# Attention heads on one core: where the waits for split weights and probabilities stand

## The edit

On GpSimd the query weights are split first, with a semaphore of their own, and the key and value weights after them. TensorE waits for the query weights ahead of the first query part and no longer ahead of the group's third head, and for the normalised probabilities ahead of the first transpose and no longer ahead of the scores. In `attend_part` both products with the high part of the probabilities come first, after a wait for that part, and the product with the low part comes last, after a wait for the low part.

```diff
-    s_w1 = sem("c_qkv_weights_split")
+    s_wq = sem("c_q_weights_split")
+    s_w1 = sem("c_kv_weights_split")
...
-        def split_k(grp):
+        def split_q(grp):
             wait_alone(pool, s_w1raw, 48 * grp + 48, s_passed)
             wait_alone(pool, s_q, LEAD + grp * 4, s_passed)
-            split(grp, 0, wkh, wkl, wk_raw)
+            split(grp, 0, wqh, wql, wq_raw, s_wq)
+
+        def split_k(grp):
+            split(grp, 1, wkh, wkl, wk_raw)
 
         def split_v(grp):
-            split(grp, 1, wvh, wvl, wv_raw)
-
-        def split_q(grp):
-            split(grp, 2, wqh, wql, wq_raw, s_w1)
+            split(grp, 2, wvh, wvl, wv_raw, s_w1)
...
             if last is not None:
+                split_q(grp + 1)
                 split_k(grp + 1)
                 split_v(grp + 1)
-                split_q(grp + 1)
             normalize(n0 + 3, 1)
...
         def attend_part(n, i, h, bl):
             if i == 0:
                 pe.wait_ge(s_ol, LEAD + n)
+            pe.wait_ge(s_pth, n * TT + i + 1)
+            T.matmul(ps[:, 5, :], vh[bl][:, i, :], pTh[:, i, :], start=(i == 0), stop=False)
+            T.matmul(ps[:, 5, :], vl[bl][:, i, :], pTh[:, i, :], start=False, stop=False)
             pe.wait_ge(s_ptl[i % 2], LEAD + n * 2 + i // 2 + 1)
-            mm = three(ps[:, 5, :], vh[bl][:, i, :], vl[bl][:, i, :], pTh[:, i, :], pTl[:, i, :],
-                       i == 0, i == TT - 1)
+            mm = T.matmul(ps[:, 5, :], vh[bl][:, i, :], pTl[:, i, :], start=False, stop=(i == TT - 1))
...
             for u in range(4):
                 n, bl, h = n0 + u, u // 2, u % 2
-                pe.wait_ge(s_pn, n + 1)
...
-                if u == 2 and more_q:
-                    pe.wait_ge(s_w1, LEAD + grp + 2)
                 if h == 1 and more_s:
                     pe.wait_ge(s_kl, m0 + bl + 2)
                 for i in range(TT):
                     if more_s:
                         scores(n + 1, i, 1 - h, nbl)
+                    if i == 0:
+                        pe.wait_ge(s_pn, n + 1)
                     turn(n, i, h)
+                    if u == 2 and more_q and i == 0:
+                        pe.wait_ge(s_wq, grp + 2)
                     if h == 0 and more_q:
                         query_part(n + 2, i, h, 1 - bl)
...
-            pe.wait_ge(s_w1, LEAD + grp + 1)
+            pe.wait_ge(s_wq, grp + 1)
```

More of the change, by code:

```diff
@@ L618, in iteration @@
             if first_c:
-                split_k(0)
+                split_q(0)
             if main:
@@ L623, in iteration @@
             if first_c:
-                split_v(0)
+                split_k(0)
             slot(7)
             if first_c:
-                split_q(0)
+                split_v(0)
             if main:
```

## The program it belongs to

```python
q = (text_hidden @ Wq).reshape(B, T_text, N_HEADS, HEAD_DIM).transpose(0, 2, 1, 3)
k = (vision_tokens @ Wk).reshape(B, T_vis, N_KV_HEADS, HEAD_DIM).transpose(0, 2, 1, 3)
v = (vision_tokens @ Wv).reshape(B, T_vis, N_KV_HEADS, HEAD_DIM).transpose(0, 2, 1, 3)
k = jnp.repeat(k, GROUPS, axis=1)
v = jnp.repeat(v, GROUPS, axis=1)
scores = jnp.einsum('bhtd,bhsd->bhts', q, k) / scale
...
attn = jax.nn.softmax(scores, axis=-1)
...
out = jnp.einsum('bhts,bhsd->bhtd', attn, v)
out = out.transpose(0, 2, 1, 3).reshape(B, T_text, N_HEADS * HEAD_DIM)
return out @ Wo
```

## Where the time went without the edit

| | before |
|---|---|
| time, median of 3 runs | 1779.73 us (1775.76 to 1784.68) |
| time of the profiled execution | 1783.63 us |
| its span | 1782.0 us |
| TensorE (PE) busy | 1482.2 us, 83% |
| VectorE (DVE) busy | 1083.5 us, 61% |
| ScalarE (ACT) busy | 815.5 us, 46% |
| GpSimd (POOL) busy | 594.2 us, 33% |
| PE in 520 to 586 us of the trace (attention) | busy 64.50 of 66 us, granted clock 1.00 |
| first matmul of the three, output projection (waits ahead of it) | x256, mean 391 ns |
| second matmul of the three, output projection (no wait ahead) | x256, mean 390 ns |
| probsT_hi, probsT_lo (written per head and part) | 589 ns, 689 ns |

### Profiler output for the unedited kernel

The page is one execution under the profiler, slowest core; times in us unless marked ns, Lnnn a source line. Parts: engine busy times, 40 slices in busy tenths (PEclk is TensorE's granted clock), DMA queues, the critical chain, the costliest instruction groups (busy, mean ns, idle before and its releaser), DMA issues. The chain is left out here.

```text
span 1782.0 us, 24812 instructions
## 1 busy us (share of the span) xinstructions
PE 1482.2 (83%) x7598; PEld 1185.8 (67%) x7606; DVE 1083.5 (61%) x2182; ACT 815.5 (46%) x1527; POOL 594.2 (33%) x621
## 2 busy tenths in 40 slices
PE   1457787788999999999879999999999754999950
PEld 1235555566777877877767877787778534999950
DVE  6887876545566566665666666565656665555524
ACT  1435344455454544444445545454545352666630
POOL 1133433323333233333313233323332102445436
PEclk8569898999999999999989999999999976999985
DMA  4201000010000000010000000000000181333327
GB/s 165 95 24 36 24 12 0 1 56 30 18 29 12 29 18 29 12 54 20 30 12 19 12 29 18 29 12 18 29 12 1 63 315 36 118 106 111 112 94 248
DMA packets 60426, 93.10 MB, mean 52 GB/s; under 512 B 4176, under 2 KB 33360, under 8 KB 60384
## 3 DMA queue, kind: packets, MB, share of 16 engines
q1 hardware_dynamic: 54144, 72.14, 11.4%
q0 software_dynamic: 6240, 20.45, 3.8%
HBM read 72.12 MB, written 20.45 MB: 52 GB/s over the span
## 5 line engine op out<-in xcount | busy, mean ns | idle before, releaser
L644 POOL TENSOR_SCALAR probs<-probs,row_sum_inv 128x512 f32<-128x512 f32 x256 | 175.9, 694 | 483.2 <-DVE row_sum_inv L1352 483.2
L916 ACT ACTIVATE probsT_hi<-ps 128x512 fp32r<-128x512 f32 x256 | 150.6, 589 | 261.8 <-PE ps L1830 261.8
L1333 DVE CUSTOM_DVE_ANT_0 masked_scores<-ps,penalty 128x512 f32<-128x512 f32 x256 | 174.7, 683 | 48.7 <-PE ps L1671 31.8
L889 ACT ACTIVATE probs<-masked_scores,neg_max 128x512 f32<-128x512 f32 x256 | 184.6, 721 | 30.2 <-DVE neg_max L1333 29.9
L1364 DVE TENSOR_TENSOR probsT_lo<-ps,probsT_hi 128x512 fp32r<-128x512 f32 x256 | 176.4, 689 | 33.0 <-ACT probsT_hi L916 29.8
L1830 PE MATMUL ps<-ident,probs 128*128 128x128 f32 x1024 | 154.4, 274 | 1.6 <-DVE probsT_lo L1364 1.0
L1830 PEld LDWEIGHTS ps<-ident,probs 128*128 128x128 f32 x1024 | 128.3, 142 | 35.7 <-DVE probsT_lo L1364 1.4
L1380 DVE TENSOR_TENSOR oT_lo<-ps,oT_hi 128x512 fp32r<-128x512 f32 x64 | 44.2, 691 | 153.4 <-ACT oT_hi L928 153.4
L1394 DVE SCALAR_TENSOR_TENSOR x_tok<-ps,y_gate,x_tok 128x512 f32<-128x512 f32 x128 | 96.1, 751 | 63.8 <-PE ps L1671 62.0
L1669 PE MATMUL ps<-kT_hi,qT_hi 128*128 128x512 f32 x256 | 111.6, 436 | 23.4 <-POOL wq_lo L555 16.5
L1669 PE MATMUL ps<-probsT_hi,v_hi 128*128 128x512 f32 x256 | 111.6, 436 | 4.5 <-DVE probsT_lo L1364 1.9
(11 more groups left out here) (300 smaller groups left out, 3818.2 us busy)
## 6 DMA issues: line engine op xcount, KB each, us to landing
expert_rows<-expert_rows SPq DMA_DIRECT2D x46, 256.0 KB, 2.1
wq_raw<-in_L_xattn_Wq SPq DMA_DIRECT2D x16, 512.0 KB, 3.2
wo_raw<-in_L_xattn_Wo SPq DMA_DIRECT2D x16, 512.0 KB, 3.2
x_tok<-in_x SPq DMA_DIRECT2D x4, 1024.0 KB, 7.2
gate_up<-in_fside_BxS2xS SPq DMA_DIRECT2D x4, 1024.0 KB, 5.2
gate_raw<-in_L_ffn_gate_w SPq DMA_DIRECT2D x8, 512.0 KB, 7.8
up_raw<-in_L_ffn_up_w SPq DMA_DIRECT2D x8, 512.0 KB, 8.6
down_raw<-in_L_ffn_down_w SPq DMA_DIRECT2D x8, 512.0 KB, 8.2
```

What stands on the lines that cost most here:

```text
L644: ins = G.tensor_scalar(pr[h][:, i, :], pr[h][:, i, :], rinv[h][:, i:i + 1], 1.0, ALU.mult, ALU.mult)
L889: A.activation(pr[h][:, i, :], sm[i][:, :], ACT.Exp, bias=nbias[h][:, i:i + 1], scale=-1.0, accum_out=rsum[h][:, i:i + 1]).then_inc(s_exp[ ...
L916: A.activation(pTh[:, i, :], ps[:, 2 + i % 2, :], ACT.Copy).then_inc(s_pth, 1)
L1333: V.tensor_tensor_reduce(out=sm[i][:, :], in0=ps[:, i % 2, :], in1=pen[:, bl, :], scale=-SCALE, scalar=3.0e38, op0=ALU.add, op1=ALU.min, a ...
```

## Expected

The prediction took TensorE to bound the kernel in the attention stage, so that every pause of it counts. Its two terms gave 1779.7 - 18 - 11 = 1751 us, range 1742 to 1764.

## Timing with the edit

The kernel now needs 1.4% less time.

The changed kernel took 1756.39 us (median of 4 runs, 1755.35 to 1758.62), the kernel before 1781.95 us (median of 4, 1775.76 to 1784.68): a ratio of 0.9863, 95% interval 0.9833 to 0.9893, or 25.6 us less between the medians (their quotient alone is 0.9857, inside the interval).

What follows compares the result with a forecast made beforehand.

Steps and rivals of the forecast that it cites:

- The pause ahead of the third head: Attention, third head of each group: TensorE waits for split weights that its scores do not need; removing this gains 18 us.
- The waits counted for it: Weight loads idle 22.7 us over 14 waits at the third heads, of which 16.5 us show as TensorE idle.
- The pause at the last attend part: Every second head's last attend part waits for probsT_lo; two high-part products cover it, 29 times 0.4 us: 11 us.
- VectorE follows: VectorE, the next limit in attention, has work for some 20 us in the 29 us of two heads, so keeps up.
- The added wait is free: The new wait between high and low products in attend_part should cost nothing once satisfied: matmuls 391 ns against 390.
- The other side of the prediction: Each of 256 added waits exposes a 0.19 us weight load: 49 us added, near 1800 us; slower given 0.03.
- counted the reordering as free: Query weights split first moves 2.6 us of key and value splitting behind them, wanted only several us later: no cost.
- the predicted 29 us: The whole gain forecast in the attention stage: 18 us at the third heads and 11 us at the last attend parts.

## Review

### Why the prediction was right, and the one step that it lacked

The main cause of the outcome is that TensorE, which sets the pace of the attention, lost two kinds of pause that came back group by group: one at the third head in 14 of the 16 groups of four heads, and one at the last attend part of every second head, 32 times. A group shrank from 60.40 to 58.12 us, and the attention stage, from its first query product to its last output projection, from 1000.9 to 966.8 us.

*The pause ahead of the third head, sized at 18 us.* Right in its mechanism. TensorE waited for the last of six steps that split the next weights, in front of scores that read none of these weights. With the order of the splits and the waits changed and the attend products left as they were, each group was 1.42 us shorter and the stage 22.1 us. The term was some 2 to 4 us small: it was taken from the idle time, 1.18 us each, with a small addition for the restart, while the distance between starts (578.21 to 580.10 over two steps that usually take 0.46 us) gives 1.43 us each, 20 us over 14 groups. The other 2 us of the stage's 22.1 are not explained.

*The waits counted for it.* The prediction took 22.7 us in 14 waits of the weight loads as this pause. Between 500 and 1400 us only 13 groups have it, at 1.6 us each; the fourteenth wait, 1.9 us, stands at the start of the second pair of batches and is still there after the change. The sum does not suffer, as it went by TensorE's own 16.5 us, which are 14 true pauses over the whole stage.

*What brings this gain.* The prediction named both the new order of splits and the moved wait. Moving the two waits alone gave 1.23 of the 1.42 us per group, since the scores and transposes that now go ahead of the wait cover 1.05 us, and that kernel took 1762.90 us. With the splits reordered as well it took 1764.72 us, which is no gain: the 3.0 us that the new order brought in the stage were lost again in front of it, as told below. An order changed alone, with the waits left in place, was not tried.

*The pause at the last attend part, sized at 11 us.* Right, and again a little small. TensorE waited for the low part of the transposed probabilities in front of three products, two of which read only the high part. With these two put first and nothing else changed the kernel took 1768.15 us against 1781.88, a ratio of 0.9929, and the stage was 13.2 us shorter; each pause is 0.43 us (568.82 to 569.71 over two steps, less 0.46), and there are 32, not the 29 of the stretch that was looked at.

*VectorE follows.* It did. The prediction gave it 20 us of work in the 29 us of two heads; the 40.5 us of 66 in the kernel before make 18.5 us for two heads. At the third heads it starts on the scores late now, with 14 new waits of 0.3 us behind its own work on the output, and TensorE does not wait for it there.

*The added wait is free.* It was: starts stay 0.23 us apart across it, and the product behind it takes 397 ns as before. The other side of the prediction, exposed weight loads and 1800 us, did not come. The Trainium skill, page "TensorE: Matmul & The Clock Gate", section "Step-by-step: what each phase is for", says that TensorE pulls weight loads ahead of running matmuls. The traces agree: where nothing waits, a load starts 0.22 to 0.23 us ahead of its matmul. Behind the new wait it starts later, at 569.12 us for a matmul at 569.26, and the matmul is not late.

*The step that it lacked: a cost of splitting the query weights first.* The sum counted the reordering as free and took all of the stage's gain for the kernel's. But the first group's weights are split ahead of the attention, while VectorE normalises the second batch and TensorE waits for it. With the query weights (1.2 and 2.3 us) in the place of the key weights (0.6 and 0.7 us), the four normalising operations took 6.36 us and not 3.15, and TensorE's wait grew from 1.90 to 5.10 us: 3.2 us. With only the first group put back into the old order they took 3.15 us again, the first query started 4 us earlier, and the kernel took 1749.29 us against 1756.39.

So that the predicted 29 us and the measured 25.6 lie close is in part luck: the stage gave 34 us, more than was forecast, and 4.8 were lost in front of it, where the prediction did not look. Of these, 3.2 us are shown to come from the change.

*What stays open.* The rest of the loss in front of the stage, 1.6 us in the kernel after, goes with TensorE at half its clock behind that wait: its eight transposes took 1.82 us and not 1.09. But the same happened behind the short waits of 1.91 and 1.90 us in two other kernels (1.92 and 1.90 us), and not in the kernel before, so it can't be put down to the longer wait. One of these two, the kernel with only the two waits moved, has the same code there as the kernel before, so a difference between runs is likely, but not shown. The part behind the stage was 2.6 us longer in the trace of the kernel after, for no known reason. And putting the first group back is worth 7.1 us by the medians and 4.5 by the traces. The profiled execution of that kernel was the slowest of its five, 2.7 us over the median, which accounts for the difference between the two figures but not for the 7.1 us, of which the shorter normalising explains 3.2.

### What to carry to other kernels

On the engine that sets the pace, put a wait right ahead of the first instruction that reads what it waits for, and among products of one sum start with those whose operands land first: 0.43 us of operand latency vanished behind 0.46 us of products. Size such pauses by the distance between starts, not by the idle column, as matmuls overlap in the trace. And when work is reordered on an engine off the path, look at every place where the same helper runs: a prologue can put the long piece beside something that it slows. Here the waits moved and the attend products reordered, with every split left in its old order, would have kept nearly all of the gain: an estimate from the group lengths is 1.23 + 0.85 of the 2.28 us. That kernel was not run.

### What the runs showed of the hardware

Beside GpSimd, a plain VectorE operation with one tile as input, from and to SBUF, waits until GpSimd's operation has ended. Normalising one 128x512 tile took 0.54 us with GpSimd idle. Beside GpSimd it took 1.24, 1.26, 2.61 and 1.48 us, in step with GpSimd's 1.28, 1.22, 2.34 and 1.44 us, and each ended 0.3 us after GpSimd's operation. GpSimd lost a little too: its 1.22 us for wq_hi are 1.05 us in the later groups. The waiting shows as a longer duration of the VectorE instruction, not as idle time ahead of it.

The Trainium skill, page "SBUF — State Buffer", section "SBUF: two separate sides", says that VectorE and GpSimd share a pair of ports under an exclusive lock held for a whole instruction, so that the other one blocks in full; on VectorE's side it names operations in a mode that uses both ports, or with two inputs in SBUF. Which mode the normalising ran in no trace shows. Its durations agree with a lock: an even split of bandwidth would about double the 0.54 us, by our estimate, and not make them 2.61.

Operations that read PSUM were not slowed. All 256 of masked_scores took between 669 and 694 ns in the kernel after, one of them (at 567.60 us) while GpSimd normalised probabilities, and x_tok took 0.75 us beside wq_lo (at 575.24 us), which is its average.

The granted clock around TensorE's wait of 5.10 us for that normalising (390.6 to 395.7 us), in the kernel after (busy us and count of each engine, then the granted clock):

```profile
389.00:392.00 3.00, 1.58 (x7) 0.96 (x6) 2.91 (x4) 1.32 (x2) 2.82 (x3) 1.00 0.00 0
392.00:395.60 3.60, 0.00 (x0) 0.00 (x0) 3.60 (x2) 0.63 (x1) 3.60 (x3) 1.00 0.00 0
395.60:397.00 1.40, 1.32 (x7) 1.32 (x8) 0.03 (x1) 0.31 (x1) 1.02 (x2) 0.60 0.00 0
397.00:398.00 1.00, 1.00 (x5) 0.90 (x4) 0.68 (x1) 0.74 (x2) 0.00 (x0) 0.50 0.00 0
398.00:402.00 4.00, 4.00 (x16) 3.16 (x16) 0.70 (x2) 0.14 (x1) 0.00 (x0) 0.84 0.00 0
```

It was 1.00 (2.4 GHz) while TensorE stood still, fell to 0.50 (1.2 GHz) after it had started again, and was back at 1.00 by 402 us. With TensorE's wait at 1.90 us it fell in two of four kernels.
